# Low halves of q and k made by VectorE from the projection's PSUM bank

## The chip, the cores and the metric

The kernel runs on one core of a Trainium2 chip. The metric is the device time of one execution in microseconds. Three timed runs of the kernel before took 2585.21, 2588.16 and 2588.68 us; the median is 2588.16 us.

## The reference

The input x has the shape (8, 512, 32, 32). Two layers with residuals are computed in float32:

```
x = x + attention(groupnorm(x))       # 8 heads of 64 channels, 1024 tokens per image
x = x + conv3x3(relu(groupnorm(x) * mask)) + bias
q = t @ Wq.T + bq ; k = t @ Wk.T + bk ; v = t @ Wv.T + bv
scores = q k^T / 8 ; attn = softmax(scores) ; out = attn v
```

The kernel keeps float32 accuracy with 16-bit matmuls by splitting a number into a high half (its float16 rounding) and a low half (what the rounding left, again in float16). q and k are split in this way, and three products of halves stand for one float32 product.

## The kernel before

The first stage is the attention, the second the convolution. The attention goes through 8 images in 8 slots each; a slot is one block of 128 queries against all 1024 keys, and has 8 units (one per block of keys). While the scores of a half image are used, q and k of the next half (t = 0 to 15) are projected. A half of 512 tokens has 8 projections: four column blocks j of k (which = 0) and four of q (which = 1). They are spread over two slots: k in a slot with r = 0, q in one with r = 1, one projection in each odd unit.

Every engine has its own program, written out in order by the functions `slot`, and the engines meet through semaphores. A part of the images runs in a hardware loop, the last two images are written out after it.

One projection works like this. TensorE sums twelve matmuls into the single bank `qk_bank` (`project_qk`, L668, L685). ScalarE reads the bank twice (`qk_evacuate`, L909): once into the float32 tile `qk32` (L914) and once into the float16 tile `qk_hi` (L918), both with scale 1/256 and the bias. VectorE makes `qk_lo = qk32 - qk_hi` (`split_qk`, L1256, L1260) at the end of the next unit. When four column blocks are split, SP moves high and low halves by DMA to the operand tiles (`move_qk`, L407). TensorE may start the next projection into the bank when ScalarE has written `qk_hi` (semaphore `qk_out`).

In the same units TensorE makes score tiles for the running maximum (`max_tile`, L703) into a ring of three banks; VectorE reduces them (`nmax`, L1274) and frees the ring. In the middle of a slot ScalarE gathers the maxima of the next slot (`gather_shift`, L930), and SP sends them by DMA as one row of `q_b` (`send_shift`, L423); TensorE waits for it in the next slot ahead of its second score matmuls (L724). SP's queue also carries the loads of x (`load_x`, L458) and the weights of the convolution (`u_scratch`). In the first two slots of an image VectorE takes the group norm's moments of the next image. In the last two images it has other work instead, the first statistics of the convolution (`tail`). With the value projections (L695) VectorE reads a bank, scales it and adds a row of SBUF (L1286).

Of the kernel before, what the change touches and what calls it, by code (L numbers as in the profile page):

```python
# [25 lines left out]
ALU = mybir.AluOpType  # L26
ACT = mybir.ActivationFunctionType
# [3 lines left out]
B, C, HW = 8, 512, 32  # L31
S = HW * HW
NC = C // P
# [10 lines left out]
WSCALE = 256.0  # L44
# [116 lines left out]
def build(nc, x, wqT, wkT, wvT, chan, bv, wcu, const, out):  # L161
# [11 lines left out]
    with top:  # L173
        def sem(name):
            return top.enter_context(nc.semaphore(name))

        def sb(stack, name, shape, dt):
            return stack.enter_context(nc.sbuf_tensor(name, shape, dt))
# [3 lines left out]
        prm = sb(top, "prm", [P, 20], F32)  # L182
# [19 lines left out]
        qk_bank = bank[7]  # L202
# [4 lines left out]
        s1 = {n: sem(n) for n in (  # L207
            "w_loaded0", "w_loaded1", "w_hi_done", "w_split", "x_loaded", "x_first0", "x_first1", "x_first2",
            "x_first3", "xr_loaded0", "xr_loaded1", "kb_clear", "fixed_set", "xn_ready", "xn_hi", "xn_split",
            "qk_ready", "qk_out", "qk_full", "qk_split", "qk_moved", "ring_full", "ring_free",  # L210
            "min_done", "min_clear", "shift_made", "shift_sent", "shift_row", "scores_full", "exp_done", "pv_done", "sum0", "sum1",
            "u_in", "u_act", "u_pool",
            "u_out0", "u_out1", "u_out2", "den_full", "pv_out", "den_out", "den_in", "recip_done", "recip_out", "recip_in", "o_done", "resid_done", "x1_stored", "value_out")}
# [80 lines left out]
        qk_hi = sb(st1, "qk_hi", [P, 2, NC, HALF], F16)  # L294
        qk_lo = sb(st1, "qk_lo", [P, 2, NC, HALF], F16)
        qk32 = sb(st1, "qk32", [P, 2, HALF], F32)
# [349 lines left out]
        def _(pe):  # L646
# [18 lines left out]
                pe.wait_ge(s2["stat2_step"], (S2_AGG, S2_DEV)[k])  # L665
                statistics_sum(pe, dst, k, K8).then_inc(s1["ring_full"], 1)

            def project_qk(t, half, which, j, first=False):  # L668

                w = 1 - which  # L670
                if not first:
                    pe.wait_ge(s1["xn_split"], 2 + 4 * (t + 1))
                dst = qk_bank
                if first:
                    dst = (qk_bank, pv_bank)[j % 2]
                    if which + j > 0:
                        pe.wait_ge(s1["qk_out"], 4 * which + j)
                else:
                    pe.wait_ge(s1["qk_out"], 8 * t + 4 * which + j + 1)
                steps = [(a, b, c) for c in range(NC) for a, b in  # L680
                         ((w_hi, xn_hi), (w_hi, xn_lo), (w_lo, xn_hi))]
                for n, (a, b, c) in enumerate(steps):
                    if first and n % 3 == 0:
                        pe.wait_ge(s1["xn_split"], 2 + c + 1)
                    mm = pe.matmul(dst[:], a[:, w, c, j * P:(j + 1) * P], b[:, half, c],  # L685
                                   start=(n == 0), stop=(n == len(steps) - 1))
                mm.then_inc(s1["qk_ready"], 1)
# [41 lines left out]
            def sum_prob(h, kc):  # L729

                if kc == 0:
                    pe.wait_ge(s1["qk_out"], 1 + 16 * B)
                    pe.wait_ge(s1["den_out"], h)
                for e in range(2):
                    pe.wait_ge(s1["exp_done"], 4 + 16 * h + 2 * kc + e + 1)
                    for k in range(2):
                        mm = pe.matmul(qk_bank[(2 * e + k) * QR4:(2 * e + k + 1) * QR4, 0:QN], ones[:, 0:QR4],  # L737
                                       prob[:, (2 * kc + e) % 8, k * QN:(k + 1) * QN],
                                       start=(kc == 0), stop=(kc == SEG - 1))
                if kc == SEG - 1:  # L740
                    mm.then_inc(s1["den_full"], 1)
# [71 lines left out]
            for m in range(16):  # L813
                max_tile(0, m)
                if m % 4 == 1:
                    project_qk(1, 1, 0, m // 4)
            slot(0, 0, prev=False)
            with pe.Fori(0, B - 2) as i:
                ring.loop(i)
# [69 lines left out]
        def _(act):  # L889
# [16 lines left out]
                act.activation(xn_hi[:, half, c], src, ACT.Identity,  # L906
                               bias=nbias[:, c:c + 1], scale=rstd[:, c:c + 1]).then_inc(s1["xn_hi"], 1)

            def qk_evacuate(t, which, j, first=False):  # L909
                act.wait_ge(s1["qk_ready"], 8 * t + 4 * which + j + 1)  # L910
                act.wait_ge(s1["qk_split"], 8 * t + 4 * which + j + 1)
                col = (B_K, B_Q)[which] + j
                src = pv_bank if first and j % 2 else qk_bank
                act.activation(qk32[:, j % 2], src[:], ACT.Identity, bias=prm[:, col:col + 1],  # L914
                               scale=1.0 / WSCALE).then_inc(s1["qk_full"], 1)
                if j == 0 and not first:
                    act.wait_ge(s1["qk_moved"], 192 * t)
                act.activation(qk_hi[:, which, j], src[:], ACT.Identity, bias=prm[:, col:col + 1],  # L918
                               scale=1.0 / WSCALE).then_inc(s1["qk_out"], 1)

            def exp_tile(h, s, u, e, added=True):
                act.wait_ge(s1["scores_full"], 16 * h + 2 * u + e + 1)
# [129 lines left out]
            for c in range(NC):  # L1052
                normed(0, 1, c, first=True)
            for j in range(NC):
                qk_evacuate(1, 0, j)
            gather_shift(0, first=True)
            slot(0, 0, prev=False)
            with act.Fori(0, B - 2) as i:
# [174 lines left out]
        def _(dve):  # L1233
# [19 lines left out]
                dve.tensor_tensor(xn_lo[:, half, c], src, xn_hi[:, half, c], ALU.subtract)\  # L1253
                    .then_inc(s1["xn_split"], 1)

            def split_qk(t, which, j):  # L1256
                n = 8 * t + 4 * which + j
                dve.wait_ge(s1["qk_full"], n + 1)
                dve.wait_ge(s1["qk_out"], 1 + n + 1)
                dve.tensor_tensor(qk_lo[:, which, j], qk32[:, j % 2], qk_hi[:, which, j], ALU.subtract)\  # L1260
                    .then_inc(s1["qk_split"], 1)

            def add_tile(h, s, kc):
                dve.wait_ge(s1["exp_done"], 4 + 16 * h + 2 * kc + 1)
# [385 lines left out]
            for n, k in enumerate((1, 0, 2)):  # L1650

                if n:
                    dve.wait_ge(s1[f"w_loaded{n % 2}"], 16 * (n // 2 + 1))
                hi, lo = (t_[:, k].rearrange("p c n -> p (c n)") for t_ in (w_hi, w_lo))
                src = stage[:, n % 2].rearrange("p c n -> p (c n)")
                if n:
                    dve.tensor_scalar(hi, src, WSCALE, None, ALU.mult).then_inc(s1["w_hi_done"], 1)
                dve.wait_ge(s1["w_hi_done"], n + 1)
                dve.scalar_tensor_tensor(out=lo, in0=src, scalar=WSCALE, in1=hi,
                                         op0=ALU.mult, op1=ALU.subtract).then_inc(s1["w_split"], 1)  # L1660
                if n == 0:
                    for c in range(NC):
                        split_norm(0, 0, c, first=True)
                if n == 1:
                    split_qk(0, 0, 0)
            for n in range(1, 2 * NC):
                split_qk(0, n // NC, n % NC)
            for g in range(HPH):
                split_norm(0, 1, g, first=True)
                value_item(g, 0, g)  # L1670
            for m in range(16):
                max_item(0, m, first=True)
                if m in (6, 10, 14):
                    split_qk(1, 0, m // 4 - 1)
            slot(0, 0, prev=False)
            with dve.Fori(0, B - 2) as i:
                ring.loop(i)
# [118 lines left out]
```

## Time and profile before

| | us |
|---|---|
| median of three runs | 2588.16 |
| the profiled execution | 2590.36 |
| its span, first to last instruction | 2588.6 |
| TensorE busy | 2503.5 |
| VectorE busy | 1941.9 |
| ScalarE busy | 1141.2 |
| GpSimd busy | 1124.1 |

The span is what the trace covers, and the execution's own time is a little longer. Matmuls overlap: a matmul of 512 columns is shown with some 0.38 us, though the next one starts 0.22 us later, so TensorE's busy time hides short gaps. A new projection is best found by its first weight load (PEld, L685). The attention stage ends at about 1826 us.

### The profile page before, as it was taken

To read this page: it belongs to the slowest core of one execution; us is meant where nothing else is said; L and a number is where in the kernel's file an instruction comes from. 1 tells how busy PE (TensorE), PEld (TensorE's weight loads), DVE (VectorE), ACT (ScalarE), POOL (GpSimd) and SP (SyncE) were. 2 spreads that over 40 slices of the span, in tenths; PEclk is the share of its full clock that TensorE was granted. 3 is DMA by queue.
4 is the path that set the end of the run, shared out by engine and by line. 5 is a ranking of instruction groups with operands and counts; after the bars stand their busy time and mean duration, and the time that the engine had idled before them with its cause. 6 is when DMAs were issued, how large, how long until landed. Compare 5 with 4: busy or idle time off the path is not lost.

```text
span 2588.6 us, 39691 instructions
## 1 busy us (share of the span) xinstructions
PE 2503.5 (97%) x11720; PEld 988.0 (38%) x11720; DVE 1941.9 (75%) x2647; ACT 1141.2 (44%) x2059; POOL 1124.1 (43%) x971
## 2 busy tenths in 40 slices
PE   6999999999999999999999999999989999999999
PEld 2333333333333333333333333333444444444444
DVE  5887788777787787787878898976666967967515
ACT  4455555555545555555555554566232132132100
POOL 1466476557556646655655664554112021020000
PEclk9999999999999999999999999999999999999999
DMA  5324253251533415323242432521444734633534
GB/s 159 83 72 118 65 132 87 61 136 52 128 84 98 112 39 141 94 78 106 71 122 79 113 104 75 130 70 45 171 164 143 262 130 163 239 135 131 195 106 171
DMA packets 209916, 301.71 MB, mean 117 GB/s; under 512 B 82209, under 2 KB 131489, under 8 KB 209697
## 3 DMA queue, kind: packets, MB, share of 16 engines
q1 hardware_dynamic: 209696, 299.02, 38.7%
q8 instruction: 109, 1.79, 0.3%
q14 instruction: 111, 0.90, 0.1%
HBM read 195.54 MB, written 52.69 MB: 96 GB/s over the span
## 4 chain that ended last, share of the span: by engine, by line
PE 83%; DVE 7%; DMA 3%; issue 3%; ACT 2%; SPq 1%; POOL 1%; DVEq 0%; ACTq 0%; POOLq 0%
PE bank L844 27%; PE bank L750 16%; PE bank L724 14%; PE bank L685 11%; PE bank L703 8%; PE bank L695 6%; DVE nmax L1274 2%; DMA q_b<-shift 1%; PE bank L713 1%; DVE prob_sum L1268 1%; ACT prob L927 1%; DVE qk_lo L1260 1%; SPq L419 1%; DVE bn L225 0%; PE bank L737 0%
## 5 line engine op out<-in xcount | busy, mean ns | idle before, releaser
L1274 DVE TENSOR_REDUCE nmax<-bank 128x1 f32<-128x512 f32 x1024 | 657.6, 682 | 233.5 <-PE bank L703 229.4
L927 ACT ACTIVATE prob<-bank 128x512 f32<-128x512 f32 x1024 | 560.6, 593 | 501.3 <-PE bank L724 499.0
L844 PE MATMUL bank<-v,u_slab 128*128 128x512 f16 x3456 | 748.8, 380 | 0.0
L1103 POOL TENSOR_TENSOR prob_sum<-prob_sum,prob 128x512 f32<-128x512 f32 x354 | 501.6, 1417 | 373.8 <-ACT prob L927 372.8
L750 PE MATMUL bank<-prob,val 128*64 128x512 f32 x2048 | 497.8, 607 | 0.0
L844 PEld LDWEIGHTS bank<-v,u_slab 128*128 128x128 f16 x3456 | 338.7, 98 | 408.3 <-issue 3.3
L703 PE MATMUL bank<-k_a,q_a 128*128 128x512 f16 x1024 | 384.4, 383 | 14.9 <-DVE nmax L1274 7.0
L1268 DVE TENSOR_TENSOR prob_sum<-prob_sum,prob 128x512 f32<-128x512 f32 x354 | 358.8, 1014 | 3.5 <-issue 0.3
L724 PE MATMUL bank<-q_a,k_a 128*128 128x512 f16 x1024 | 315.6, 381 | 16.5 <-ACT prob L927 15.0
L724 PE MATMUL bank<-q_b,k_b 128*128 128x512 f16 x1024 | 306.0, 381 | 11.3 <-DMA q_b<-shift 11.3
L750 PEld LDWEIGHTS bank<-prob,val 128*64 128x64 f32 x2048 | 124.7, 136 | 249.7 <-issue 207.1
L685 PE MATMUL bank<-xn_hi,w_hi 128*128 128x512 f16 x512 | 194.9, 381 | 8.0 <-DVE xn_lo L1253 7.8
L703 PEld LDWEIGHTS bank<-k_a,q_a 128*128 128x128 f16 x1024 | 99.8, 98 | 266.6 <-issue 95.6
L685 PE MATMUL bank<-xn_lo,w_hi 128*128 128x512 f16 x512 | 194.9, 381 | 0.0
L685 PE MATMUL bank<-xn_hi,w_lo 128*128 128x512 f16 x512 | 194.8, 380 | 0.0
L914 ACT ACTIVATE qk<-bank,prm 128x512 f32<-128x512 f32 x128 | 87.9, 687 | 232.0 <-PE bank L685 232.0
L1103 POOL TENSOR_TENSOR prob_sum<-prob 128x512 f32<-128x512 f32 x59 | 74.8, 1268 | 211.8 <-ACT prob L927 210.7
L724 PEld LDWEIGHTS bank<-q_a,k_a 128*128 128x128 f16 x1024 | 94.8, 98 | 179.5 <-ACT prob L927 76.6
L262 POOL TENSOR_TENSOR rstd<-ve,fixed 128x4 f32<-128x4 f32 (+1 forms) x12 | 14.7, 1223 | 337.3 <-DVE ve L243 337.3
L1109 POOL TENSOR_TENSOR den_sb<-pv_sb,den_sb 128x512 f32<-128x512 f32 x64 | 89.4, 1397 | 161.7 <-DMA den_sb<-recip_scratch 161.7
L1260 DVE TENSOR_TENSOR qk_lo<-qk,qk_hi 128x512 f16<-128x512 f32 x128 | 131.5, 1028 | 28.9 <-ACT qk_hi L918 19.0
L724 PEld LDWEIGHTS bank<-q_b,k_b 128*128 128x128 f16 x1024 | 99.7, 98 | 129.3 <-DMA q_b<-shift 15.8
(137 smaller groups left out, 2517.5 us busy)
## 6 DMA issues: line engine op xcount, KB each, us to landing
u_slab<-u_scratch SPq DMA_DIRECT2D x72, 1024.0 KB, 5.0
xs<-x SPq DMA_DIRECT2D x28, 1024.0 KB, 5.6
tile<-x_scratch SPq DMA_DIRECT2D x27, 1024.0 KB, 7.0
u_scratch<-u_w SPq DMA_DIRECT2D x96, 192.0 KB, 2.8
q_a<-qk_hi SPq DMA_DIRECT2D x64, 256.0 KB, 5.0
den_sb<-recip_scratch SPq DMA_DIRECT2D x128, 128.0 KB, 2.9
x_scratch<-xr SPq DMA_DIRECT2D x16, 1024.0 KB, 4.6
xr<-x SPq DMA_DIRECT2D x15, 1024.0 KB, 7.8
```

The costliest lines, as they stand in the source:

```text
L685: mm = pe.matmul(dst[:], a[:, w, c, j * P:(j + 1) * P], b[:, half, c], start=(n == 0), stop=(n == len(steps) - 1))
L695: mm = pe.matmul(dst[:], a[:, half, c, g * TOK:(g + 1) * TOK], b[:, 2, c], start=(n == 0), stop=(n == len(steps) - 1))
L703: pe.matmul(dst[:].rearrange("p (k t) -> p k t", t=TOK), q_a[half][:, m // 2, tok], k_a[half][:, 4 * (m % 2):4 * (m % 2) + 4, tok], start= ...
L724: mm = pe.matmul(sc_bank[b][:].rearrange("p (j t) -> p j t", t=TOK), k_op[half][:, u, tok], q_op[half][:, e, :, tok], start=(part == 0), s ...
L750: pe.matmul(pv_bank[e * D:(e + 1) * D, :], val[s // HPH][:, s % HPH, kc * D:(kc + 1) * D], prob[:, (2 * kc + e) % 8], start=(kc == 0), sto ...
L844: mm = pe.matmul(bank_at(pos, co)[:].rearrange("p (i n) -> p i n", i=2), slab[:, l, c, co * P:(co + 1) * P], image[v][:, 2 * c:2 * c + 2, ...
L927: act.activation(prob[:, (2 * u + e) % 8], sc_bank[bank_turn(s * 16 + 2 * u + e, 16 * HPI)[0]][:], ACT.Exp, scale=float(D) ** -0.5).then_i ...
L1103: nc.gpsimd.tensor_tensor(acc, in0, prob[:, (2 * kc + 1) % 8], ALU.add).then_inc(s1["sum1"], 1)
L1109: nc.gpsimd.tensor_tensor(den_sb[:], pv_sb[:], den_sb[:], ALU.mult).then_inc(s1["o_done"], 1)
L1260: dve.tensor_tensor(qk_lo[:, which, j], qk32[:, j % 2], qk_hi[:, which, j], ALU.subtract)\
L1268: dve.tensor_tensor(acc, in0, prob[:, (2 * kc) % 8], ALU.add).then_inc(s1["sum0"], 1)
L1274: dve.tensor_reduce(nmax[:, m // 2, m % 2:m % 2 + 1], src[:], AX.X, ALU.max, negate=True)\
```

## The change

For 117 of the 128 projections ScalarE writes `qk_hi` first, waits for it, and then writes `qk32 = bias - qk_hi` from that SBUF tile. VectorE then makes `qk_lo = bank / 256 + qk32`, straight from the PSUM bank. So the bank is free only after VectorE: TensorE waits for `qk_split` (one count per split; two counts are given at the start) in place of `qk_out`. The eight projections of t = 0 and the first three of t = 1 (`first`, `early`) keep the old form. At the end, `sum_prob`, which uses the same bank, waits for `qk_split` too.

```
@@ project_qk (TensorE)
+                elif early:
+                    pe.wait_ge(s1["qk_out"], 8 * t + 4 * which + j + 1)
                 else:
-                    pe.wait_ge(s1["qk_out"], 8 * t + 4 * which + j + 1)
+                    pe.wait_ge(s1["qk_split"], 2 + 8 * t + 4 * which + j)
@@ sum_prob (TensorE)
-                    pe.wait_ge(s1["qk_out"], 1 + 16 * B)
+                    pe.wait_ge(s1["qk_split"], 2 + 16 * B)
@@ qk_evacuate (ScalarE)
-                act.activation(qk32[:, j % 2], src[:], ACT.Identity, bias=prm[:, col:col + 1],
-                               scale=1.0 / WSCALE).then_inc(s1["qk_full"], 1)
+                if first or early:
+                    act.activation(qk32[:, j % 2], src[:], ACT.Identity, bias=bias,
+                                   scale=1.0 / WSCALE).then_inc(s1["qk_full"], 1)
                 if j == 0 and not first:
                     act.wait_ge(s1["qk_moved"], 192 * t)
-                act.activation(qk_hi[:, which, j], src[:], ACT.Identity, bias=prm[:, col:col + 1],
-                               scale=1.0 / WSCALE).then_inc(s1["qk_out"], 1)
+                hi = act.activation(qk_hi[:, which, j], src[:], ACT.Identity, bias=bias, scale=1.0 / WSCALE)
+                if first or early:
+                    hi.then_inc(s1["qk_out"], 1)
+                    return
+                hi.then_inc(s1["qk_full"], 1)
+                act.wait_ge(s1["qk_full"], 8 * t + 4 * which + j + 1)
+                act.activation(qk32[:, j % 2], qk_hi[:, which, j], ACT.Identity, bias=bias,
+                               scale=-1.0).then_inc(s1["qk_out"], 1)
@@ split_qk (VectorE)
-                dve.tensor_tensor(qk_lo[:, which, j], qk32[:, j % 2], qk_hi[:, which, j], ALU.subtract)\
-                    .then_inc(s1["qk_split"], 1)
+                if early:
+                    ins = dve.tensor_tensor(qk_lo[:, which, j], qk32[:, j % 2], qk_hi[:, which, j], ALU.subtract)
+                else:
+                    ins = dve.scalar_tensor_tensor(out=qk_lo[:, which, j], in0=qk_bank[:], scalar=1.0 / WSCALE,
+                                                   in1=qk32[:, j % 2], op0=ALU.mult, op1=ALU.add)
+                ins.then_inc(s1["qk_split"], 1)
```

## Rows read from the trace of the kernel before

**Rows 1.** The page: busy time, share of the span and instructions of each engine.

```profile
PE 2503.5 (97%) x11720; PEld 988.0 (38%) x11720; DVE 1941.9 (75%) x2647; ACT 1141.2 (44%) x2059; POOL 1124.1 (43%) x971
```

**Rows 2.** Chain of waits, 290 to 510 us, shares by line.

```profile
by line: PE bank L750 27.0%; PE bank L724 23.7%; PE bank L685 17.7%; PE bank L703 12.9%; PE bank L695 9.6%; DMA q_b<-shift 2.3%; PE bank L713 2.1%; issue 1.6%; ACT prob L927 1.1%; DVE nmax L1274 1.0%; DVE val L1286 0.6%; ACT shift L936 0.2%
```

**Rows 3.** Groups: operation, shapes, count; busy us, mean ns; idle before, its releasers.

```profile
L1260 DVE TENSOR_TENSOR qk_lo<-qk,qk_hi 128x512 f16<-128x512 f32 x128 | 131.5, 1028 | 28.9 <-ACT qk_hi L918 19.0 <-DVE den_sb L1295 8.3 <-DVE ve L243 1.7
...
L914 ACT ACTIVATE qk<-bank,prm 128x512 f32<-128x512 f32 x128 | 87.9, 687 | 232.0 <-PE bank L685 232.0
...
L906 ACT ACTIVATE xn_hi<-xs,nbias,rstd 128x512 f16<-128x512 f32 x60 | 48.4, 807 | 0.0
```

**Rows 4.** Single lines: count, then duration in ns as min/median/max.

```profile
L1260 DVE TENSOR_TENSOR qk_lo<-qk,qk_hi x128: 677/786/1764, 28.9 to 1672.9; 128x512 f16<-128x512 f32 x128
...
L1286 DVE SCALAR_TENSOR_TENSOR val<-bank,bv_row x64: 677/692/692, 48.3 to 1700.7; 128x512 f32<-128x512 f32 x64
```

**Rows 5.** Timeline of VectorE, splits: start us, duration us, instruction, idle before.

```profile
299.33 0.69 DVE L1260 TENSOR_TENSOR qk_lo<-qk,qk_hi 128x512 f16<-128x512 f32 x1 [0.36 <-DVE den_sb L1295]
...
330.26 0.79 DVE L1260 TENSOR_TENSOR qk_lo<-qk,qk_hi 128x512 f16<-128x512 f32 x1 [0.25 <-DVE den_sb L1295]
...
338.82 0.68 DVE L1260 TENSOR_TENSOR qk_lo<-qk,qk_hi 128x512 f16<-128x512 f32 x1
...
416.46 1.76 DVE L1260 TENSOR_TENSOR qk_lo<-qk,qk_hi 128x512 f16<-128x512 f32 x1
```

**Rows 6.** Timeline of weight loads: the first load of the projection after each of those.

```profile
299.80 0.10 PEld L685 LDWEIGHTS bank<-xn_hi,w_hi 128*128 128x128 f16 x1
...
330.84 0.10 PEld L685 LDWEIGHTS bank<-xn_hi,w_hi 128*128 128x128 f16 x1
...
338.51 0.10 PEld L685 LDWEIGHTS bank<-xn_hi,w_hi 128*128 128x128 f16 x1
...
418.11 0.10 PEld L685 LDWEIGHTS bank<-xn_hi,w_hi 128*128 128x128 f16 x1
```

**Rows 7.** Timeline of ScalarE: an activation and one that needs its result.

```profile
327.82 0.69 ACT L947 ACTIVATE u_g<-u_g 128x576 f32<-128x576 f32 x1
328.54 0.52 ACT L950 ACTIVATE u_w<-u_g 128x384 f16<-128x384 f32 x1
```

**Rows 8.** Timeline of SP's DMA issues ahead of the second slot.

```profile
342.51 0.38 SPq L467 DMA_DIRECT2D xs<-x  x1
...
344.14 0.74 SPq L427 DMA_DIRECT2D q_b<-shift  x1
```

**Rows 9.** Timeline of TensorE's matmuls at the shift row.

```profile
348.37 0.38 PE L703 MATMUL bank<-k_a,q_a 128*128 128x512 f16 x1
349.32 0.60 PE L724 MATMUL bank<-q_b,k_b 128*128 128x512 f16 x2 [0.57 <-DMA q_b<-shift]
```

**Rows 10.** The page's DMA issues: count, KB each, median us from issue to landing.

```profile
xs<-x SPq DMA_DIRECT2D x28, 1024.0 KB, 5.6
```

**Rows 11.** Chain of waits, 1500 to 1570 us, shares by line.

```profile
by line: DVE prob_sum L1268 14.6%; DVE nmax L1274 14.0%; issue 10.3%; DVE qk_lo L1260 10.0%; DMA den_col<-den_sb 8.1%; SPq L419 6.4%; DVE xn L1339 6.3%; PE bank L695 5.9%; DVE xn L1344 5.4%; SPq L421 3.4%; DVE xn L1352 3.0%; SPq L534 2.9%; 
```

**Rows 12.** Stretches: length; busy PE, PEld, DVE, ACT, POOL; clock; DMA. Second: splits alone.

```profile
1500.00:1568.00 68.00, 62.65 (x280) 23.13 (x279) 61.05 (x80) 35.69 (x72) 40.59 (x37) 0.95 0.50 133
...
1500.00:1528.00 28.00, 4.29 (x3) 1.00 0.20 64
```

**Rows 13.** Timeline of VectorE: the last split of k and q but one there.

```profile
1553.41 1.76 DVE L1260 TENSOR_TENSOR qk_lo<-qk,qk_hi 128x512 f16<-128x512 f32 x1
```

**Rows 14.** Timeline of TensorE's matmuls: its long waits for the ring.

```profile
1527.36 0.39 PE L703 MATMUL bank<-k_a,q_a 128*128 128x512 f16 x1 [1.22 <-DVE nmax L1274]
...
1560.25 0.61 PE L703 MATMUL bank<-k_a,q_a 128*128 128x512 f16 x1 [3.53 <-DVE nmax L1274]
...
1674.28 0.38 PE L695 MATMUL bank<-w_hi,xn_hi 128*128 128x512 f16 x1 [1.42 <-DVE nmax L1274]
```

**Rows 15.** Timeline of weight loads: the projection after the split of rows 13.

```profile
1549.83 0.10 PEld L685 LDWEIGHTS bank<-xn_hi,w_hi 128*128 128x128 f16 x1
```

More of the change, by code:

```diff
@@ L666, in first_pair_stat, with project_qk @@
                 statistics_sum(pe, dst, k, K8).then_inc(s1["ring_full"], 1)
-            def project_qk(t, half, which, j, first=False):
+            def project_qk(t, half, which, j, first=False, early=False):
                 w = 1 - which
@@ L815, in _ @@
                 if m % 4 == 1:
-                    project_qk(1, 1, 0, m // 4)
+                    project_qk(1, 1, 0, m // 4, early=True)
             slot(0, 0, prev=False)
@@ L907, in normed, with qk_evacuate @@
                                bias=nbias[:, c:c + 1], scale=rstd[:, c:c + 1]).then_inc(s1["xn_hi"], 1)
-            def qk_evacuate(t, which, j, first=False):
+            def qk_evacuate(t, which, j, first=False, early=False):
                 act.wait_ge(s1["qk_ready"], 8 * t + 4 * which + j + 1)
@@ L912, in qk_evacuate @@
                 col = (B_K, B_Q)[which] + j
+                bias = prm[:, col:col + 1]
                 src = pv_bank if first and j % 2 else qk_bank
-                act.activation(qk32[:, j % 2], src[:], ACT.Identity, bias=prm[:, col:col + 1],
-                               scale=1.0 / WSCALE).then_inc(s1["qk_full"], 1)
+                if first or early:
+                    act.activation(qk32[:, j % 2], src[:], ACT.Identity, bias=bias,
+                                   scale=1.0 / WSCALE).then_inc(s1["qk_full"], 1)
                 if j == 0 and not first:
                     act.wait_ge(s1["qk_moved"], 192 * t)
-                act.activation(qk_hi[:, which, j], src[:], ACT.Identity, bias=prm[:, col:col + 1],
-                               scale=1.0 / WSCALE).then_inc(s1["qk_out"], 1)
+                hi = act.activation(qk_hi[:, which, j], src[:], ACT.Identity, bias=bias, scale=1.0 / WSCALE)
[6 more added lines that the diff above has]
+                               scale=-1.0).then_inc(s1["qk_out"], 1)
             def exp_tile(h, s, u, e, added=True):
@@ L1054, in _ @@
             for j in range(NC):
-                qk_evacuate(1, 0, j)
+                qk_evacuate(1, 0, j, early=j < NC - 1)
             gather_shift(0, first=True)
@@ L1254, in split_norm, with split_qk @@
                     .then_inc(s1["xn_split"], 1)
-            def split_qk(t, which, j):
+            def split_qk(t, which, j, early=False):
                 n = 8 * t + 4 * which + j
@@ L1664, in _ @@
                 if n == 1:
-                    split_qk(0, 0, 0)
+                    split_qk(0, 0, 0, early=True)
             for n in range(1, 2 * NC):
-                split_qk(0, n // NC, n % NC)
+                split_qk(0, n // NC, n % NC, early=True)
             for g in range(HPH):
@@ L1673, in _ @@
                 if m in (6, 10, 14):
-                    split_qk(1, 0, m // 4 - 1)
+                    split_qk(1, 0, m // 4 - 1, early=True)
             slot(0, 0, prev=False)
```

## The prediction

> **What bounds the kernel now.** I read the page's busy times first: TensorE is busy in 97% of the span and VectorE in 75% [rows 1]. Then the chain of waits over one image of the attention stage (290 to 510 us): every large share is a TensorE line, the first VectorE line is `nmax` with 1.0%, and the lines of this change (ScalarE's evacuation, VectorE's `qk_lo`) are not in it [rows 2]. So in the loop TensorE's own order sets the end. VectorE time that is saved there is worth nothing unless TensorE waits for it, and a new wait of TensorE costs its length. From 1500 us on the chain is another one: VectorE's lines lead it, `qk_lo` with 10.0% [rows 11], VectorE is busy for 61.05 of 68 us [rows 12], and TensorE stands still for it, 3.53 us in one place [rows 14]. There VectorE sets the end and what it saves can come back. So the sum has two parts of opposite sign. The times of waits come from setting VectorE's timeline beside that of the weight loads.
>
> **Instructions, one by one.** There are 128 evacuations (t = 0 to 15, eight each); 11 keep the old form, 117 change. No instruction is added on any engine, and no DMA issue is moved.
>
> VectorE: the old `qk_lo` takes 1028 ns in the mean [rows 3], from 677 to 1764 ns [rows 4]. The new form is not in the trace; the nearest row is `val<-bank,bv_row`, the same operation with one PSUM and one SBUF input: 677 to 692 ns [rows 4]. It ran 64 times in the same stage and never stretched. I take 0.69 us. Lower end 0.68 us; upper end the old mean, 1.03 us, if the stretching came from something that the new form keeps. At 0.69 VectorE is freed of 117 x 0.34 = 40 us in all, 1.07 us in the long ones (1.76 us).
>
> The Trainium skill, VectorE: DVE Perf Modes, section "The TRN2 errata", gives a VectorE instruction from PSUM a larger fixed part than one from SBUF, 120 cycles against 58. That speaks against the change by an estimated 0.065 us per split (62 cycles at its 0.96 GHz), some 1.3 us over the 20 waits counted below. The rows don't show this difference: the fastest SBUF split and the fastest `val` both take 677 ns [rows 4].
>
> ScalarE: the second activation now needs the first one's result. Dependent activations stand 0.03 us apart (327.82 + 0.69 = 328.51, the next starts at 328.54) [rows 7], while the two evacuations of before overlap (0.69 + 0.68 us, the second starting 0.59 after the first). The second reads SBUF: bounds are 0.52 us (384 elements, [rows 7]) and 0.81 us (`xn_hi<-xs`, from SBUF with bias and scale as tiles, [rows 3]); I take 0.72. So the pair takes 0.69 + 0.03 + 0.72 = 1.44 us in place of 1.27: 0.17 us more, between 0 and 0.26. ScalarE hides that: before the evacuations it was idle for 232.0 us in 128 [rows 3], 1.8 us each. Queued behind it are the next `exp` and, in every slot, the gather of the shift row; if that cover were gone, 0.17 us in each of the seven images with a wait at the shift row (below) is 1.2 us. For j = 0 the wait on `qk_moved` comes before the first activation; that transfer was over slots ago, nothing. The wait in `sum_prob` comes in the last slots, after every split, nothing.
>
> **The new wait of TensorE.** The next projection must now wait for VectorE's split, which stands one unit behind, in place of ScalarE's `qk_out`. Behind it in TensorE's queue stand the unit's weighing and all scores after it. How late is the split today against the next projection's first weight load? For the signal I add 0.05 us (between dependent activations it is 0.03, [rows 7]).
> - Halves without statistics (t even): a split of 416.46 + 1.76 = 418.22 [rows 5] against a load at 418.11 [rows 6] is 0.11 late. With 0.69 it ends at 417.15, 0.96 early. The others there were early already. No wait.
> - Halves with the moments of the next image on VectorE (t odd), first split of k: 299.33 + 0.69 = 300.02 against 299.80 [rows 5, 6]: 0.22 + 0.05, about 0.28 us of wait. First split of q: 330.26 + 0.79 = 331.05 against 330.84; less 0.10 for the shorter form, 0.16. Second split of q: 338.82 + 0.68 = 339.50 against 338.51, 0.99 late. VectorE works without a gap from the split before to this one, so what TensorE has lost already shifts both: from split to split VectorE needs 339.50 - 331.05 = 8.45 us, TensorE from load to load 338.51 - 330.84 = 7.67, so 0.78 more. Sum 0.28 + 0.16 + 0.78 = 1.22 us.
>
> Most of the 0.78 finds a wait that is there already. In this slot TensorE waits for the shift row: the matmul before starts at 348.37, the next could follow 0.22 us later at 348.59 and starts at 349.32: 0.73 us [rows 9]. The shift is issued at 344.14, behind a 1 MB load issued at 342.51 in the same queue [rows 8], whose kind lands 5.6 us after issue (342.51 + 5.6 = 348.1) [rows 10]. I take it that the row lands when that queue has drained. The load follows VectorE's reciprocal, which is delayed by 0.44 (0.28 + 0.16), not by 1.22. Then the row is there at 349.32 + 0.44 = 349.76, TensorE arrives at 348.59 + 1.22 = 349.81, and 0.49 us per image remains. Seven images have such a half (in the first, 0.28 is missing because the old form stays there): 7 x 0.49 - 0.28 = **3.1 us lost**. If the row lands late by TensorE's own delay, all of it stays: 7 x (1.22 + 0.17) - 0.28 = 9.5 us.
>
> **The stretch where VectorE sets the end.** Between 1500 and 1565 us TensorE waits 1.22 and 3.53 us for `nmax` [rows 14], 4.75 us. VectorE's three splits up to 1528 us take 4.29 us [rows 12]; at 0.69 each they take 2.07, 2.2 less, and the chain carries that on through SP's moves of k and the DMA of the denominators (`den_col`) [rows 11] to VectorE's reciprocal. The split at 1553.41 takes 1.76 us [rows 13] and shrinks by 1.07. In exchange TensorE waits for it: it ends at 1555.17 and the load that it would hold starts at 1549.83 [rows 15]. In the new kernel it starts 2.2 us earlier and takes 0.69, so it ends at 1551.9; TensorE, ahead by some 0.8 from the 1.22 us wait, would be there at 1549.0: 2.9 us. So 4.75 becomes 2.9, **1.9 us gained**. In the next stretch of this kind the wait of 1.42 us at 1674.28 [rows 14] goes; I leave 0.1 us of it for small new waits: **1.3 us gained**. The bounds of this part: nothing, and 4.75 + 1.42 = 6.2 us. One more thing can move it: after the 3.53 us the `nmax` matmul shows 0.61 in place of 0.39 us [rows 14] and the granted clock of the stretch is 0.95 [rows 12], so the clock fell from 2.4 to 1.2 GHz for a while after that idle. Whether 2.9 us leads to the same, no row says; up to 2 us either way lies in the range.
>
> **Sum.** The profiled execution took 2590.36 us, its span 2588.6 and 1.8 around it; it lies 2.2 us above the median of 2588.16. Loss 3.1, gain 3.2: 2590.3 for that execution, 2588.1 on the median. I forecast **2588 us, no change**. What a measurement of this kernel can tell from no change is about 0.2%, 5.2 us.
>
> **Rivals.**
> - Slower: the shift row goes with TensorE. ScalarE's gather stands behind the evacuation and an `exp` of the unit that TensorE now starts late. If the row's time is set by that and not by the queue, nothing is given back: 9.5 us lost, against 3.2 gained or none: 2594.4 to 2597.7, 2596. For it: SP issues the shift only 1.6 us after the load (344.14 against 342.51), so it waits for something behind the load. Against: the load in front of it needs longer than the 1.22 us of delay. It decides from the point at which the row's landing moves by over 0.5 us. Chance 0.20.
> - Slower: the new split stretches like the old one (1.03 us in the mean, 1.76 in the long ones). Then the even halves wait too, 0.11 + 0.05 in two places of each image, 7 x 0.32 = 2.2 us, and the gains at the end are gone: 3.1 + 2.2 = 5.3 lost. The projection at 1549.83 would wait to 1555.17 + 0.05, 5.4 us, in place of the 3.53 later: 1.9 more. 7.2 lost: 2595.4. Against: 64 of 64 at most 692 ns. Chance 0.05.
> - Faster: VectorE's saved time is worth all of TensorE's waits at the end (6.2 us) and up to 2 us of clock, and the shift row absorbs more: 2582. For it: in that stretch the chain runs through VectorE. Against: the new wait at 1549.83 takes its place. Chance 0.14.
> - The forecast: 0.61.
>
> The likeliest case alone spans 2584 to 2593. The range goes to both other sides: 2582 to 2597. Faster 0.15, same 0.61, slower 0.24.
>
> **What would show it.** Right: `qk_lo` near 0.69 us with hardly a spread; ScalarE's `qk32` starting after the end of `qk_hi`; TensorE's first projection load waiting for `qk_lo`, 0.2 to 0.8 us, three times in each odd half, never in an even one; the wait at the shift row of the second slot nearly gone; the 3.5 us wait for `nmax` at 1560 replaced by one of about 3 us for `qk_lo` some 10 us before. Wrong: `qk_lo` over 0.8 us; waits for it in the even halves; a wait for the shift row as long as before; an attention stage that ends over 5 us earlier or later.

## The result, and the profile after

The changed kernel took 2593.43 us (median of 15 runs, 2589.44 to 2596.76); the kernel before took 2588.68 us (15 runs beside it). The ratio is 1.0019, 95% interval 1.0012 to 1.0026: 4.8 us slower, where I had forecast no change. The profiled execution has a span of 2594.94 us, that of before 2588.56: 6.4 us more.

The first rows are the page's busy times, the groups and single lines of the instructions changed (columns as in [rows 3, 4]), and the chain of waits from 290 to 510 us:

```profile
PE 2508.7 (97%) x11720; PEld 989.6 (38%) x11720; DVE 1904.9 (73%) x2647; ACT 1156.2 (45%) x2059; POOL 1089.0 (42%) x971
```

```profile
L922 ACT ACTIVATE qk_hi<-bank,prm 128x512 f16<-128x512 f32 x128 | 87.9, 687 | 222.5 <-PE bank L687 217.7 <-DMA k_b<-qk_hi 2.9 <-DMA k_a<-qk_lo 1.9
L928 ACT ACTIVATE qk<-qk_hi,prm 128x512 f32<-128x512 f16 x117 | 84.5, 722 | 3.9
```

```profile
L1273 DVE SCALAR_TENSOR_TENSOR qk_lo<-bank,qk x117: 674/685/692, 101.1 to 1679.2; 128x512 f16<-128x512 f32 x117
L1271 DVE TENSOR_TENSOR qk_lo<-qk,qk_hi x11: 681/685/694, 29.1 to 74.0; 128x512 f16<-128x512 f32 x11
```

```profile
by line: PE bank L752 25.1%; PE bank L726 23.6%; PE bank L687 19.3%; PE bank L705 12.5%; PE bank L697 9.6%; issue 3.3%; PE bank L715 2.1%; ACT prob L937 1.4%; DVE nmax L1288 1.0%; DVE val L1300 0.6%; DVE dm L237 0.4%; ACT qk_hi L922 0.3%; D
```

The instructions cost what was forecast: the split 685 ns in the median with a spread of 18 ns, ScalarE's second activation 722 ns. VectorE is busy 37 us less than in [rows 1], TensorE 5 us more; GpSimd, whose instructions did not change, is busy 35 us less. Against [rows 2] one share of the chain has grown: "issue", from 1.6% to 3.3%, with a little more of ScalarE's `prob`. "Issue" is time in which an engine waited for nothing that the profile shows; the fetch of its instructions is a thing that these views don't show. The window holds one back edge of the hardware loop, the branch from the end of its body to the start; each engine passes it five times. So I looked there.

ScalarE at that edge, first pass: before, then after (start, duration, idle before and its releaser).

```profile
316.46 0.69 ACT L914 ACTIVATE qk<-bank,prm 128x512 f32<-128x512 f32 x1 [1.64 <-PE bank L685]
317.05 0.68 ACT L918 ACTIVATE qk_hi<-bank,prm 128x512 f16<-128x512 f32 x1
319.62 1.08 ACT L927 ACTIVATE prob<-bank 128x512 f32<-128x512 f32 x2 [1.89 <-PE bank L724]
```

```profile
316.30 0.69 ACT L922 ACTIVATE qk_hi<-bank,prm 128x512 f16<-128x512 f32 x1 [1.64 <-PE bank L687]
317.02 0.72 ACT L928 ACTIVATE qk<-qk_hi,prm 128x512 f32<-128x512 f16 x1
321.77 1.09 ACT L937 ACTIVATE prob<-bank 128x512 f32<-128x512 f32 x2 [4.03 <-issue]
```

ScalarE's list of waits has this as a row that before lacks (total us, times, longest):

```profile
ACT prob L937 <- issue: 20.3, 5, 4.3
```

Each engine meets its branch a sixth time, when the loop is left and nothing is jumped to. There ScalarE (branch at 1424.33 us, with the store named below issued 1.00 us ahead) goes on 0.08 us behind it, and the same `exp` comes without a wait:

```profile
1424.89 1.07 ACT L937 ACTIVATE prob<-bank 128x512 f32<-128x512 f32 x2
```

TensorE needs that `exp`. Its matmuls after the edge, and two stretches (columns as in [rows 12]); last, the second of these stretches before:

```profile
316.55 0.39 PE L705 MATMUL bank<-k_a,q_a 128*128 128x512 f16 x1 [0.29 <-issue]
...
322.42 0.46 PE L726 MATMUL bank<-q_a,k_a 128*128 128x512 f16 x1 [2.00 <-ACT prob L937]
322.67 0.63 PE L705 MATMUL bank<-k_a,q_a 128*128 128x512 f16 x1
```

```profile
320.00:323.00 3.00, 1.00 (x4) 0.33 (x3) 0.69 (x1) 1.23 (x3) 0.00 (x0) 0.94 0.65 132
323.00:326.00 3.00, 3.00 (x8) 1.06 (x7) 2.07 (x4) 1.43 (x3) 0.91 (x1) 0.50 0.98 199
```

```profile
323.00:326.00 3.00, 3.00 (x16) 1.34 (x15) 2.08 (x5) 1.14 (x3) 1.27 (x1) 1.00 0.98 176
```

TensorE stands for 2.00 us, and then the granted clock is 0.50 (1.2 GHz) for the next 3 us: 8 matmuls, where the kernel before ran 16 at 1.00 in the same stretch. So it goes in four of the five passes (waits of 1.84 to 2.43 us); in the fifth TensorE waits 1.78 us and the clock stays at 1.00. One matmul of before moves the other way, the first behind TensorE's own edge: it had waited 1.69 us for its instructions there, now 0.29.

```profile
318.12 0.39 PE L703 MATMUL bank<-k_a,q_a 128*128 128x512 f16 x1 [1.69 <-issue]
```

SyncE's issues of the two 1 MB transfers near the edge, before and after:

```profile
310.23 0.40 SPq L467 DMA_DIRECT2D xs<-x  x1
...
316.52 0.41 SPq L446 DMA_DIRECT2D x_scratch<-xr  x1
```

```profile
308.99 0.40 SPq L467 DMA_DIRECT2D xs<-x  x1
...
316.10 0.41 SPq L446 DMA_DIRECT2D x_scratch<-xr  x1
```

Both come earlier: each stands behind work that VectorE's shorter splits let through sooner. In the trace's record of branches, ScalarE's branch is at 316.54 before and 317.09 after (the second activation waits for the first, and the branch stands behind that wait). So the store `x_scratch<-xr` was issued 0.02 us ahead of the branch and is now issued 0.99 us ahead. TensorE's branch is at 312.92 and 312.75: the load `xs<-x` was issued 2.69 us ahead of it, now 3.76. (The expectation of e1 below gives 316.84 for ScalarE's branch after, 0.3 us later; the record of branches has 317.09, 0.55 us later.)

That gave **theory H**: behind its branch an engine fetches its instructions through the same DMA engines as the data, a 1 MB transfer just ahead of the fetch delays it, and the change has pushed ScalarE's branch behind the store. Rivals: **theory S**, the earlier store by itself costs this, wherever the branch is; **theory W**, the odd half's new waits cost it, as in the prediction.

### The profile page after: what moved, and what is told of

It is laid out like the page before. It is cut to its first block, busy times and chain, and to the rows that moved or that the text cites. A ratio compares the mean times of both kernels' runs of the same rounds, so it can differ in the third digit from the quotient of the medians.

```text
span 2594.9 us, 39691 instructions
## 1 busy us (share of the span) xinstructions
PE 2508.7 (97%) x11720; PEld 989.6 (38%) x11720; DVE 1904.9 (73%) x2647; ACT 1156.2 (45%) x2059; POOL 1089.0 (42%) x971
## 4 chain that ended last, share of the span: by engine, by line
PE 85%; DVE 6%; issue 3%; DMA 2%; ACT 2%; POOL 1%; SPq 1%; DVEq 0%; ACTq 0%; POOLq 0%
PE bank L846 27%; PE bank L752 16%; PE bank L726 14%; PE bank L687 12%; PE bank L705 8%; PE bank L697 6%; DVE nmax L1288 2%; PE bank L715 1%; ACT prob L937 1%; DVE prob_sum L1282 1%; DMA q_b<-shift 1%; DMA den_sb<-recip_scratch 0%; DVE bn L225 0%; PE bank L739 0%; DMA den_col<-den_sb 0%
## 5 line engine op out<-in xcount | busy, mean ns | idle before, releaser
L1288 DVE TENSOR_REDUCE nmax<-bank 128x1 f32<-128x512 f32 x1024 | 664.5, 685 | 262.7 <-PE bank L705 257.6
L1282 DVE TENSOR_TENSOR prob_sum<-prob_sum,prob 128x512 f32<-128x512 f32 x354 | 351.2, 992 | 3.5 <-issue 0.3
L922 ACT ACTIVATE qk_hi<-bank,prm 128x512 f16<-128x512 f32 x128 | 87.9, 687 | 222.5 <-PE bank L687 217.7
L995 ACT ACTIVATE v<-v 128x2176 f16<-128x2176 f32 x24 | 48.4, 2016 | 225.1 <-DVE v L1450 104.8
L1003 ACT ACTIVATE y<-bank 128x512 f32<-128x512 f32 x48 | 28.3, 597 | 268.2 <-PE bank L846 242.6
```

Source lines behind the costliest of these rows:

```text
L922: hi = act.activation(qk_hi[:, which, j], src[:], ACT.Identity, bias=bias, scale=1.0 / WSCALE)
L1282: dve.tensor_tensor(acc, in0, prob[:, (2 * kc) % 8], ALU.add).then_inc(s1["sum0"], 1)
L1288: dve.tensor_reduce(nmax[:, m // 2, m % 2:m % 2 + 1], src[:], AX.X, ALU.max, negate=True)\
```

## The experiments

All beside the kernel before on the same chip: 2588.16 us (11 runs) for the first four, 2588.49 (23) for the next four, 2587.88 (23) for the last three. "Loop" is the time from ScalarE's first to its last branch, five passes; "gap" the time from its branch to its first instruction in the next pass; "lead" how far ahead of that branch the store is issued. Loop, gap and lead are those of the one profiled execution of each kernel.

| kernel | median us | ratio, 95% interval | loop us | gap us | lead us |
|---|---|---|---|---|---|
| before | 2588.68 | | 1096.0 | 2.4 to 3.0 | 0.02 (first four) |
| changed | 2593.43 | 1.0019 [1.0012, 1.0026] | 1107.3 | 4.4 to 4.7 | 0.7 to 1.0 |
| e1 | 2580.32 | 0.9964 [0.9951, 0.9976] | 1090.6 | 2.6 to 3.2 | 0.03 to 0.3 |
| e2 | 2597.37 | 1.0036 [1.0023, 1.0049] | 1104.0 | 4.8 to 4.9 | 0.75 |
| e3 | 2578.12 | 0.9963 [0.9950, 0.9976] | 1090.7 | 2.5 to 2.7 | -1.0 (behind) |
| e4 | 2578.52 | 0.9967 [0.9955, 0.9979] | 1090.1 | 3.0 to 3.2 | 0.3 |
| e6 | 2580.28 | 0.9964 [0.9951, 0.9977] | 1091.7 | 2.5 to 2.7 | -1.0 |
| e7 | 2587.36 | 0.9995 [0.9986, 1.0004] | 1094.6 | 2.5 to 2.8 | -1.5 |
| e8 | 2596.75 | 1.0033 [1.0021, 1.0044] | 1101.2 | 4.4 to 4.6 | 1.0 |
| e9 | 2592.31 | 1.0018 [1.0008, 1.0027] | 1107.0 | 4.4 to 4.8 | 0.6 to 1.1 (dummy) |
| e10 | 2586.01 | 0.9991 [0.9982, 1.0000] | 1098.8 | 2.5 to 2.8 | -1.0 |
| e11 | 2584.23 | 0.9983 [0.9974, 0.9992] | 1090.2 | 2.5 to 3.0 | 0.03 |
| e12 | 2578.82 | 0.9963 [0.9950, 0.9976] | 1090.9 | 2.5 to 2.8 | -1.0 |

**e1 and e4: the old form for single projections.** e1 gives it back to the projection at the loop's end alone (k, j = 3 of the odd half, t odd in the prediction); e4 to that one and the three with the odd half's waits.

```
+OLD = [(1, 0, 3)]                                  # e4: [(1, 0, 0), (1, 0, 3), (1, 1, 0), (1, 1, 1)]
...
-                        qk_evacuate(t + 1, r, u // 2)
+                        qk_evacuate(t + 1, r, u // 2, early=(1 - s // HPH, r, u // 2) in OLD)
```

> The changed kernel, but the projection at the end of the hardware loop's body (fourth column block of k, in the first slot of an image) keeps the old form; all others are new. Theory H (held branch): in the changed kernel ScalarE's second activation waits for the first, so ScalarE reaches the loop's branch some 0.3 us later in the span (316.84 against 316.54 us), behind SP's 1 MB store of x1, and its instructions come back after 4.44 us instead of 2.84; TensorE then waits about 2.2 us for exp in five passes and runs at the lower clock for another 1.7. With the old form there ScalarE's gap is 2.9 us or less again, TensorE's wait at the second slot's start is gone, and the time is 2580 to 2586 us, 8 to 13 us below the changed kernel. Theory S (store earlier): the gap comes from the store alone, which VectorE's shorter split has brought forward; the gap stays over 4 us and the time stays at 2591 to 2595. Theory W (the slower rival of the prediction): the loss is TensorE's waits in the odd halves; 2591 to 2595 too.

> The new form only where VectorE's old split was stretched or ScalarE has room: old form at the loop's end (as in the first run) and for the first split of k and the first two of q in odd halves, whose projections waited 0.28, 0.16 and 0.78 us for the split. H: like the first run and 0.3 us less per image for the waits that go, 2 to 3 us: 2578 to 2584. W: 6 to 9 us below the first run. If the waits cost nothing in the end: the same as the first run within 1 us.

One of eight projections undone in one half of each image turns a loss of 4.8 us into a gain of 8. It can't be the shape of the change; it is that place. ScalarE in e1, first pass:

```profile
317.25 0.68 ACT L923 ACTIVATE qk_hi<-bank,prm 128x512 f16<-128x512 f32 x1
320.17 1.08 ACT L938 ACTIVATE prob<-bank 128x512 f32<-128x512 f32 x2 [2.24 <-PE bank L753]
```

The store stays as early as in the changed kernel (3.34 us behind TensorE's branch in e1, 3.35 in the changed kernel, 3.60 before), yet the gap is that of before: this speaks against theory S. And e4, with its three waits gone, gives no more than e1: the matmul that starts at 1500 us before starts 5.96 us earlier in e1, 6.10 in e4. Theory W falls.

**e2: the wait alone, in the kernel before.** Nothing is computed in another way; ScalarE's second evacuation at the loop's end waits for the first.

```
+                if hold:
+                    act.wait_ge(s1["qk_full"], 8 * t + 4 * which + j + 1)
...
+                        qk_evacuate(t + 1, r, u // 2, hold=s == 0 and u == 7)
```

> The kernel before with one edit: in the projection at the end of the loop's body ScalarE's second activation waits for the first, as in the changed kernel, though it doesn't need to. H: ScalarE's gap after the loop's branch grows from 2.84 to over 4 us; TensorE comes back late there too in this kernel (1.7 us), which hides most of it, so TensorE loses 0.3 to 1 us in each of five passes: 1 to 5 us in all, 2590 to 2594. S: the gap stays at 2.8 to 3.0 us, the time at 2587 to 2590.

A wait that holds ScalarE for a fraction of a microsecond costs 9 us, more than expected. The store is no earlier here than before (315.00 us, and TensorE too runs 1.5 us earlier than before at that point), so theory S falls: the late branch is enough to bring the store ahead of it. The clock stays at 1.00 behind the edges here (waits of 1.08 to 1.74 us for `exp`). ScalarE in this kernel, first pass:

```profile
315.68 0.69 ACT L920 ACTIVATE qk_hi<-bank,prm 128x512 f16<-128x512 f32 x1
320.85 1.08 ACT L929 ACTIVATE prob<-bank 128x512 f32<-128x512 f32 x2 [4.49 <-issue]
```

**e3: the change as it is, the store behind the branch.** Here ScalarE's pair keeps its length and the store keeps its traffic; only its issue moves.

```
+                        sp.wait_ge(s1["qk_out"], 1 + 8 * (t + 1) + 4)
+                        sp.sem_inc(s_passed, 1)
                         store_x1(t - 1, img - 1, 1)
```

> The changed kernel, but SP issues the store of x1 in an image's first slot only when ScalarE has ended the slot's last evacuation, about 1.5 us later than now and after ScalarE's branch. H and S, if the store's traffic is what holds the instruction fetch: ScalarE's gap falls from 4.4 to 3 us or less and the time to 2580 to 2587 us. If the held activation alone (without the store) makes the gap: it stays at 4.4 us and the time at 2591 to 2595.

```profile
316.64 0.72 ACT L930 ACTIVATE qk<-qk_hi,prm 128x512 f32<-128x512 f16 x1
319.49 1.09 ACT L939 ACTIVATE prob<-bank 128x512 f32<-128x512 f32 x2 [2.12 <-PE bank L754]
```

ScalarE again waits for TensorE, not for instructions, and the whole is 10 us faster than before, more than expected. The gap, 2.5 to 2.7 us, is no longer than before: the late branch alone, without the store ahead of it, costs nothing.

**e9 and e7: traffic or order, and what the store was worth before.** e9 is e3 with another 1 MB (xr into the last image's part of x1, written again later) issued in the store's old place. e7 is e3's edit in the kernel before.

```
+                        sp.wait_ge(s1["resid_done"], 1 + 4 * t)
+                        sp.sem_inc(s_passed, 1)
+                        sp.dma_start(x1_img[B - 1][:, :, HALF:S], xr[1][:]).then_inc(s1["dummy"], 16)
                         sp.wait_ge(s1["qk_out"], 1 + 8 * (t + 1) + 4)
```

> The changed kernel with the x1 store held as above, and in the store's old place another DMA of the same 1 MB (to a part of x1 that is written later, so it adds 5 MB of traffic to the program). If it is the transfer beside ScalarE's back edge that holds ScalarE (traffic), the gap goes back to about 4.4 us, TensorE loses 2 to 3 us a pass and the time is 2588 to 2595. If it is the place of the real store in SyncE's order, or SyncE's own branch, the gap stays at 2.5 us and the time at 2576 to 2581.

> The kernel before, with only SyncE's x1 store at the loop's end held until ScalarE's last evacuation. If the store at its old place never cost the kernel before anything (it was issued 0.02 us ahead of ScalarE's branch, and ScalarE's gap was 2.8 us), this is no change: 2586 to 2590, and the 10 us that the store edit gains on the changed kernel come from the change's own shorter splits. If a later store alone frees time at the back edge, ScalarE's gap falls from 2.8 to 2.5 us and five passes give some 2 us, 2585 to 2587; if more than 4 us come, the gains seen so far belong to the store and not to the change.

In e9 the real store stays where e3 put it and the loss is back: gap, loop and time are those of the changed kernel. Its SyncE and its ScalarE:

```profile
315.81 0.40 SPq L559 DMA_DIRECT2D x_scratch<-xr  x1
317.75 0.40 SPq L446 DMA_DIRECT2D x_scratch<-xr  x1
```

```profile
316.80 0.72 ACT L934 ACTIVATE qk<-qk_hi,prm 128x512 f32<-128x512 f16 x1
321.54 1.08 ACT L943 ACTIVATE prob<-bank 128x512 f32<-128x512 f32 x2 [4.01 <-issue]
```

So it is a transfer issued ahead of the branch that holds the fetch, not SyncE's order.

The traces' DMA records show the fetch itself, as packets of two instruction queues: one moves 16 KB at a time, first seen some 1 us behind TensorE's branch, the other 8 KB. (The records don't name the engine; I go by the times.) In e3 an 8 KB packet starts 0.91 to 0.92 us behind ScalarE's branch in all five passes. In the changed kernel, e2, e8 and e9 one starts 2.9 to 3.3 us behind the branch, and in all these 20 passes 3.90 to 3.96 us behind the issue of the store (or of the other 1 MB). In the changed kernel and e2 the store's packets start 0.94 us behind its issue, and when the 8 KB packet starts 486 to 507 of its 512 have ended. The packet takes 0.3 to 0.5 us either way, and ScalarE goes on 1.2 to 1.4 us after its end. (In e2 another 8 KB packet comes near the branch, ahead of this one; ScalarE goes on 3.3 us or more after it.) So the fetch isn't slower beside the transfer: it starts only when the transfer is nearly through.

e7 shows no change that can be told: in the kernel before the store was already late enough.

**e8: the tail.** The old form in the last two halves projected, behind the loop.

```
+def last_two(img, s):
+    return isinstance(img, int) and (img == B - 1 or img == B - 2 and s >= HPH)
...
+                        qk_evacuate(t + 1, r, u // 2, early=last_two(img, s))
```

> The changed kernel with the old form of the low halves in the last two halves projected (t = 14 and 15), behind the loop. The prediction put a gain of 3.2 us there and the two traces show TensorE's lag shrink by about 4 us between 1500 us and the end. If that gain is the change's, it goes: 2596 to 2598, 3 to 4 us above the changed kernel (2593.4) and 8 to 10 above the kernel before. If the lag shrinks for another reason (the clock), the time stays at 2593 to 2594.

3.3 us slower than the changed kernel by the medians; the two intervals overlap a little (1.0021 to 1.0026), so the size is uncertain. Its old split stretches again and TensorE's waits for `nmax` are back:

```profile
1559.87 1.75 DVE L1276 TENSOR_TENSOR qk_lo<-qk,qk_hi 128x512 f16<-128x512 f32 x1
```

```profile
1566.71 0.39 PE L710 MATMUL bank<-k_a,q_a 128*128 128x512 f16 x1 [3.46 <-DVE nmax L1293]
...
1681.85 0.38 PE L702 MATMUL bank<-w_hi,xn_hi 128*128 128x512 f16 x1 [1.43 <-DVE nmax L1293]
```

In the traces every kernel with the old tail needs 1173.2 to 1176.6 us from ScalarE's last branch to the end, every kernel with the new one 1166.5 to 1172.0. e8 shows one thing more. Its loop is the changed kernel's, instruction for instruction, with the same gaps (4.4 to 4.6 us), but took 1101.2 us and not 1107.3: TensorE waited for `exp` 1.97 us at the longest, and in no pass did the clock fall behind that wait.

```profile
765.53 0.39 PE L731 MATMUL bank<-q_a,k_a 128*128 128x512 f16 x1 [1.97 <-ACT prob L942]
```

```profile
766.00:769.00 3.00, 3.00 (x16) 1.35 (x15) 2.53 (x4) 1.54 (x3) 1.27 (x1) 1.00 0.98 194
```

A pass of this loop takes 220.0 to 220.9 us where the clock stays (the changed kernel's fifth, all of e8's) and 221.6 to 222.1 where it falls; in e3 it takes 218.1 to 218.2. So the held fetch costs some 2 us a pass, and the clock some 1.7 more where it falls. A wait of 1.84 us was followed by the lower clock in the changed kernel and not in e8, so the length of the wait alone doesn't tell.

**e6: both cures.** The store of e3, and the old form for the three projections of the odd half with waits.

> The changed kernel with two edits: SyncE's x1 store at the loop's end waits for ScalarE's last evacuation, and the three projections of the odd half whose waits the prediction priced (k j=0, q j=0, q j=1) keep the old form. Held branch (theory H): ScalarE's gap at the back edge is 2.5 us as with the store edit alone, and the time is 2574 to 2581, the same as with either cure alone (2578.1 and 2578.5), because the odd-half waits are recovered at the shift row and are worth nothing by 1500 us. If the odd-half waits did cost the 3.1 us of the prediction, this one is 3 us below 2578, at 2575, beyond both.

2580.3 against 2578.1, the intervals on each other: no loss shows, though these intervals alone could hide 3 us. The traces say why there is none. With the waits for the split gone, the wait for the shift row is back in e6, 0.30 to 1.25 us per image, 0.55 in the first:

```profile
348.91 0.61 PE L729 MATMUL bank<-q_b,k_b 128*128 128x512 f16 x2 [0.55 <-DMA q_b<-shift]
```

**e10, e11 and e12: where the loop's gain comes from.** With the store out of the way the loop is 5 us shorter than before. The suspect is TensorE's own edge and the load `xs<-x` ahead of it. e10 holds that load in e3; e11 issues it earlier in the kernel before; e12 has it early in e3.

```
 # e10
+                    sp.wait_ge(s1["qk_full"], 8 * (t + 1) + 3)
+                    sp.sem_inc(s_passed, 1)
                     load_x(img + 1, 1)
 # e11, e12: in send_sums, between the denominators and their reciprocals
+                if between:
+                    between()
                 sp.wait_ge(s1["recip_done"], h + 1)
```

> The kernel of the store edit (2578.1 us; the change, with the x1 store behind ScalarE's last evacuation), in which SyncE's 1 MB load of xs at the loop's end is held until ScalarE's third qk_hi, so that it is issued some 1.9 us before TensorE's branch (3.7 us in that kernel, 2.7 us in the kernel before). What is open: the loop of that kernel is 5.3 us shorter than that of the kernel before, though the odd-half waits are there. Theory L (load): TensorE's own fetch behind its branch waits for that load, which the shorter splits had issued earlier; then TensorE's idle at its back edge goes from 0.2 to 0.6 us back to 0.8 to 1.7 us, and the time to 2582 to 2585. Rival (the 5 us come from less VectorE time anywhere else): the idle stays, 2577 to 2580.

> The kernel before, without the change, with the same 1 MB load issued earlier, between the sending of the denominators and the return of their reciprocals (some 8 us before). Theory L: TensorE's idle at its back edge falls from 0.8 to 1.7 us to 0.2 to 0.6 us a pass and the time to 2582 to 2586, without any change to the low halves. If the load isn't what holds TensorE, 2587 to 2590; if the load delays the reciprocals, above 2590.

> The change with both edits of SyncE's order: the x1 store behind ScalarE's last evacuation, the xs load between the sending of the denominators and their reciprocals. By the theories of the held branch and of the load, each of the two fetches then has the DMA engines to itself: 2574 to 2578, at or below the store edit alone (2578.1). If the load's place is worth nothing once it is earlier than 3 us before TensorE's branch, 2577 to 2580.

The first matmul behind TensorE's edge, and the load, in e10 and then in e11, first pass:

```profile
318.13 0.39 PE L709 MATMUL bank<-k_a,q_a 128*128 128x512 f16 x1 [2.06 <-issue]
```

```profile
310.83 0.41 SPq L467 DMA_DIRECT2D xs<-x  x1
```

```profile
318.33 0.39 PE L705 MATMUL bank<-k_a,q_a 128*128 128x512 f16 x1 [0.17 <-issue]
```

```profile
303.48 0.40 SPq L469 DMA_DIRECT2D xs<-x  x1
```

With the load issued 1.73 us ahead of TensorE's branch (312.56) it waits 1.69 to 2.06 us in the five passes, with 2.69 (before) 0.81 to 1.69, with 3.76 (changed) 0.5 at most, with 11.2 (e11; 10.4 in one pass) 0.2 at most. The 16 KB packet starts 2.6 to 2.8, 1.7 to 2.5, 0.9 to 1.1 and 0.9 to 1.0 us behind the branch. One pass of e8 doesn't fit: with 3.75 it waits 1.65 us, the packet 2.58 us behind the branch, and no run says why. e10 gives the loop's gain back (1098.8 us, and 2586.0 for the whole, above the 2582 to 2585 expected); e11 has all of it (1090.2 us) without any change to the low halves, and is 3.7 us faster than before. It is the same pattern on a second engine. e12 is no better than e3, as its second expectation has it: TensorE's edge is clean there, but it then waits 0.2 to 0.5 us for ScalarE's `exp`, so the next limit is reached. The best kernels are e3, e4 and e12, which can't be told apart; all beat the kernel before by some 10 us and the changed kernel by some 15.

## Why the prediction was wrong

- **What bounds the kernel.** Right: TensorE's order in the loop, VectorE from 1500 us on.
- **VectorE's split, 0.69 us.** Right: 685 ns. The rule of the Trainium skill (VectorE: DVE Perf Modes, "The TRN2 errata") by which a split from PSUM should be an estimated 65 ns longer than one from SBUF does not show: both forms have 685 ns in the median above.
- **ScalarE's pair, 1.44 us.** Right as a duration: 316.30 to 317.02 + 0.72 = 317.74 is 1.44.
- **"ScalarE hides that", "nothing".** This is the step that failed. I counted ScalarE's idle time before the evacuations as cover for 0.17 us, and the durations only. I had also written that no DMA issue is moved: none is moved in the program, but the shorter splits move issues in time. At the loop's end a branch stands behind the pair's wait, and the change puts it 0.55 us later while a 1 MB store comes 0.42 us earlier. The late branch is harmless without the store ahead of it (e3); with it the gap is 4.4 us and more, TensorE waits for `exp`, and in four passes of five its clock falls. From e3 to the changed kernel that is 1107.3 - 1090.7 = 16.6 us over five passes, 3.3 us each, for these two executions; in e8, where the same loop kept its clock, it is 1101.2 - 1090.7 = 10.5. By the medians the store's place is worth 2593.4 - 2578.1 = 15.3 us. No row of before showed such a wait on ScalarE, but "issue" rows on TensorE did, five of them, 5.8 us in all (0.81 to 1.69 each), and the chain had 1.6% "issue" [rows 2]. I left them without a price.
- **The gain on TensorE's edge.** Not foreseen either: 1096.0 - 1090.7 = 5.3 us over five passes in e3, from the load issued earlier (5.9 in e11 from the load alone).
- **The odd half's waits, 3.1 us lost.** The waits came (below, at the weight loads of the changed kernel's first image; 0.28, 0.16 and 0.78 were worked out). But TensorE's weight loads run ahead of its matmuls: against before, the first two waits delay the matmuls by 0.06 us and not at all, the third by 0.78. And that was recovered whole, where I had let 0.49 us per image stand: in e3 the third wait puts TensorE back by 0.78 us in the first image, the shift row gives 0.73 back and a later wait 0.20. The 0.73 us of before [rows 9] was also the first image's alone; the profile's idle time for that matmul, 0.57 us there, is 0.53 to 1.49 in the five after it. e4 against e1 and e6 against e3 show no loss. The rival that the shift row goes with TensorE, whose 2596 us lies near the result, is wrong too: the number was met by another cause, by luck.

```profile
299.83 0.10 PEld L687 LDWEIGHTS bank<-xn_hi,w_hi 128*128 128x128 f16 x1 [0.40 <-DVE qk_lo L1273]
...
333.30 0.10 PEld L687 LDWEIGHTS bank<-xn_hi,w_hi 128*128 128x128 f16 x1 [0.28 <-DVE qk_lo L1273]
...
341.62 0.10 PEld L687 LDWEIGHTS bank<-xn_hi,w_hi 128*128 128x128 f16 x1 [1.11 <-DVE qk_lo L1273]
```

- **The tail, 3.2 us gained.** Right, as far as e8's medians tell: 3.3 us. Its largest wait is not 2.9 us but 3.87 (2.9 to 4.2 in the other kernels with the new tail):

```profile
1564.22 0.38 PE L687 MATMUL bank<-xn_hi,w_hi 128*128 128x512 f16 x1 [3.87 <-DVE qk_lo L1273]
```

```profile
1565.00:1570.00 5.00, 5.00 (x18) 1.82 (x17) 4.43 (x7) 1.27 (x2) 2.98 (x3) 0.66 0.51 129
```

The clock falls behind it, as it did before after the 3.53 us of [rows 14]. In e3 the same wait is 3.05 us, and in the profiled execution the clock stays at 1.00:

```profile
1546.31 0.38 PE L689 MATMUL bank<-xn_hi,w_hi 128*128 128x512 f16 x1 [3.05 <-DVE qk_lo L1275]
```

```profile
1550.00:1555.00 5.00, 5.00 (x23) 1.70 (x22) 4.80 (x8) 3.66 (x7) 0.46 (x2) 1.00 0.92 323
```

**The sum again, for the profiled executions.** Up to ScalarE's first branch +0.55 us (317.09 against 316.54), the loop +11.24, from the last branch to the end -5.41 (2594.94 - 1424.33 = 1170.61 against 2588.56 - 1412.54 = 1176.02): +6.4, the difference of the spans. The predicted sum was 3.1 lost and 3.2 gained. What was missing is the loop: -5.3 that goes with TensorE's edge and +16.6 with ScalarE's. (The last part is no exact size of the tail: in the other kernels with the old tail it is 1173.2 to 1176.6, and no exact size of the loop is read from one execution either, as e8 shows.)

**What stays open.** How the gap depends on the lead between 0.3 us (3.2 us at most) and 0.6 us (4.4 and more) was not measured. That the fetch starts when the large transfer is nearly through, the DMA records show; why it isn't let through earlier, no run shows. Nor does one show what decides whether the clock falls behind a wait of some 1.8 to 2 us.

## What to carry to other kernels

A wait or a longer instruction just ahead of a hardware loop's back edge delays the engine's branch and with it the fetch behind it; look there for "issue" in the waits even where the engine has idle time, and look at which large transfers are issued in the microseconds ahead of each engine's branch: in these runs a held fetch started only when the transfer was nearly through. A faster instruction also moves the DMA issues that hang on it: list those, and ask what they now run beside. Here one wait on SyncE was worth 15 us on the changed kernel and nothing on the kernel before.

## What was not expected of the hardware

- ScalarE resumes 2.4 to 3.2 us after its branch with a 1 MB transfer issued up to 0.3 us ahead of it or behind it, and 4.4 to 4.9 us with one issued 0.6 to 1.1 us ahead. Of these the earlier store gives the shorter gap (4.4 us at a lead of 1.0, 4.7 at 0.7 in the changed kernel), since the 8 KB packet starts 3.9 us behind the store's issue in each. At the sixth branch, which isn't taken, ScalarE goes on after 0.08 us.
- TensorE, whose branch is passed 3.8 us ahead of the first matmul behind it (312.75 and 316.55 in the changed kernel), is held by a load issued 1.7 to 2.7 us ahead of its branch (0.81 to 2.06 us), and by 0.7 us at most with one issued 3.8 us ahead, but for one pass of e8 (1.65).
- The old split in the tail takes 1.13, 1.40 and 1.75 us in e8, the new one 0.69 in the same places: the one that reads PSUM in place of a second SBUF tile is not stretched.
